# An expert stage rewritten: gate in three steps, engines one to seven tiles apart, weights rounded ahead of the tiles

### What does this kernel compute?

```python
g = t @ gate_w.T + gate_b
vals, idx = jax.lax.top_k(g, K)                       # K = 4 of E = 16
w = jax.nn.softmax(vals, axis=-1) / K
full_w = jnp.zeros((T, E), jnp.float32).at[jnp.arange(T)[:, None], idx].set(w)
h = jnp.einsum('th,ehf->tef', t, w1) + b1             # 192 -> 2 * 192
x_glu, x_lin = jnp.split(h, 2, axis=-1)
x_glu = jnp.minimum(x_glu, LIMIT)
x_lin = jnp.clip(x_lin, -LIMIT, LIMIT)
h = x_glu * jax.nn.sigmoid(ALPHA * x_glu) * (x_lin + 1.0)
y = jnp.einsum('tei,eih->teh', h, w2) + b2            # 192 -> 192
out = jnp.einsum('teh,te->th', y, full_w) * K
```

### Which lines change?

- The gate on VectorE takes one clamp of the linear half (with the 1 added to its bias beforehand), one operation that clamps the other half straight from PSUM and multiplies it in, and the product with the sigmoid. ScalarE's sigmoid reads PSUM unclamped, and its result is limited to the sigmoid of the limit in the last product. The separate clamp of the gated half is gone.
- The engines' steps are set one to seven tiles apart, and each chain of five matmuls puts the two that need the low part last, with the wait for it just ahead of them.
- TensorE reads one expert number per tile, one tile ahead. The hardware loops are unrolled.
- Twelve experts' raw weights pass through six places (four of them in the room of the last two experts' weights) and are rounded ahead of the first tile; the other four follow between the first tiles.
- The scatters of the last four token tiles and the wait for all of them move from the attention block into the expert block. The buffers of the expert tiles lie where the scattered rows were, so that the weights can be rounded while rows are still on their way.
- The row ring is six tiles deep and not four. The final sum is part of the expert block; its buffers lie over the weights.
- The rounding of the expert biases moves from the end of the first attention block into it.

```diff
+LATE = 4
 RAW = 2
+STAGED = 6
+EARLY = 12
+RING = 6
+WIDE = 256 + ROW - D
 ALPHA, LIMIT, EPS = 1.702, 7.0, 1e-5
+SIG_MOST = 1 / (1 + math.exp(-ALPHA * LIMIT))
...
@@ -1411,15 +1422,14 @@
                     nc.gpsimd.tensor_tensor(cum[:, :], cum[:, :], mask[:, n % 2, :], ALU.add).then_inc(s_cum, 1)
 
                 def send_row(n, j):
-                    if not here(n):
+                    if not 0 <= n < NT - LATE:
                         return
                     if j == 0:
                         pool.wait_ge(s_entry, n + 1)
                         pool.wait_ge(s_slot, n + 1)
-                    nc.gpsimd.indirect_dma_start(slots[:, :], bass.IndirectOffsetOnAxis(sloti[:, n, j:j + 1], 0),
-                                                 row[:, n % KEEP, j, :], None).then_inc(s_sc[n % KEEP], 16)
-
-                for c in range(NT + 11):
+                    sr.send(n, j)
+
+                for c in range(NT + 9):
                     normalise(c - 6)
                     send_row(c - 10, 0)
                     send_row(c - 11, 3)
@@ -1430,8 +1440,24 @@
                     power_2(c - 7)
                     weights(c - 9)
                     keep_h(c - 8)
-                for n in range(KEEP):
-                    pool.wait_ge(s_sc[n], 16 * TOPK * ((NT - n + KEEP - 1) // KEEP))
...
+    def send(self, n, j):
+        self.nc.gpsimd.indirect_dma_start(self.slots[:, :], bass.IndirectOffsetOnAxis(self.sloti[:, n, j:j + 1], 0),
+                                          self.row[:, n % KEEP, j, :], None).then_inc(self.scattered[n % KEEP], 16)
+
+    def wait_landed(self, engine):
+        for n in range(KEEP):
+            engine.wait_ge(self.scattered[n], 16 * TOPK * ((NT - n + KEEP - 1) // KEEP))
...
+    def load(self, sp, n, place):
+        sp.dma_start(place, self.a["w12"][n]).then_inc(self.raw_in[staged(n)], 16)
+
+
+def staged(n):
+
+    return n % STAGED if n < E - 2 else n - (E - 2)
+
+
...
+        def raw(n):
+
+            return ew.raw[:, staged(n), :, :] if staged(n) < RAW else later[:, staged(n) - RAW, :, :]
...
             @block.sync
             def _(sp):
+                def load_raw(n):
+                    free = max((m for m in range(n) if staged(m) == staged(n)), default=-1)
+                    wait(sp, s_wl, 2 * (free + 1))
+                    ew.load(sp, n, raw(n))
+
+                for n in range(RAW, E - 2):
+                    load_raw(n)
                 sp.wait_ge(s_base, 1)
+                sr.wait_landed(sp)
...
-                        sp.wait_ge(s_wl, 2 * (n - RAW + 1))
-                        ew.load(sp, n)
+                    wait(sp, s_x, k - RING + 1)
+                    wait(sp, s_kept, 2 * (k - RING + 1))
+                    of_tile = bass.ds(first_slot[k % 8], 128)
+                    sp.dma_start(x[:, k % RING, 0:D], slots[of_tile, 0:D]).then_inc(s_in[k % RING], 16)
+                    sp.dma_start(x[:, k % RING, D:WIDE], slots[of_tile, 128:ROW]).then_inc(s_in[k % RING], 16)
+                    if RING <= k < RING + 2:
+                        load_raw(E - 2 + k - RING)
+
+                for n in range(4):
+                    sp.wait_ge(s_sent[n], 16 * NTILE // 4)
+                view = places[0:T * TOPK, :].rearrange("(p t j) n -> p t j n", t=NT, j=TOPK)
+                for n in range(NC):
+                    sp.dma_start(parts[:, chunk(n), :, :].rearrange("p t j n -> p t (j n)"),
+                                 view[:, chunk(n), :, :].rearrange("p t j n -> p t (j n)")).then_inc(s_in[n], 16)
+                for n in range(NC):
+                    if n % 2 == 0:
...
@@ -1555,130 +1638,141 @@
                 pe.wait_ge(s_own, 1)
                 expert = {}
 
-                def load_experts(i):
-
-                    _, values = nc.values_load_multi_w_load_instructions(
-                        own[0:1, bass.ds(i.n, 8)], engines=[mybir.EngineType.PE], min_val=0, max_val=E - 1,
+                def load_expert(k):
+
+                    if not here(k):
+                        return
+                    expert[k] = nc.values_load(
+                        own[0:1, k:k + 1], engines=[mybir.EngineType.PE], min_val=0, max_val=E - 1,
                         skip_runtime_bounds_check_because="a count of true comparisons, at least 0, limited to E - 1 on the chip")
-                    for d, value in enumerate(values):
-                        expert[i.c - 4 + d] = value
 
...
+                def chain(dst, high, low, low_done, weights):
+
+                    nc.tensor.matmul(dst, high[:, 0:128], weights(0, 128), start=True, stop=False)
+                    nc.tensor.matmul(dst, high[:, 0:128], weights(3, 128), start=False, stop=False)
+                    nc.tensor.matmul(dst, high[:, 128:256], weights(1, 128), start=False, stop=False)
+                    pe.wait_ge(*low_done)
+                    nc.tensor.matmul(dst, low[:, 0:128], weights(0, 128), start=False, stop=False)
+                    return nc.tensor.matmul(dst, low[0:66, 128:256], weights(2, 66), start=False, stop=True)
+
+                def first(k):
+                    if not here(k):
+                        return
+                    if k < E:
+                        pe.wait_ge(s_wl, 2 * (k + 1))
+                    if k == E - 2:
+                        pe.wait_ge(s_bw, 32)
+                    pe.wait_ge(s_xh, k + 1)
+                    wait(pe, s_sig, k - 1)
+                    chain(psF[k % 2][:, 0:2 * I], xh[:, k % 2, :], xl[:, k % 2, :], (s_xl, k + 1),
+                          lambda m, n: w[0:n, bass.ds(expert[k], 1), m, 0:2 * I]).then_inc(s_f, 1)
+
...
+                def second(k):
+                    if not here(k):
+                        return
+                    pe.wait_ge(s_ah, k + 1)
+                    wait(pe, s_out, k - 1)
+                    chain(psY[k % 2][:, 0:D], ah[:, k % 2, :], al[:, k % 2, :], (s_al, k + 1),
+                          lambda m, n: w[0:n, bass.ds(expert[k], 1), m, 2 * I:WCOLS]).then_inc(s_y, 1)
+
+                load_expert(0)
+                pe.wait_ge(s_bw, 16)
+                sr.wait_landed(pe)
+                for bank, lo in [(b, 256) for b in psX + psA] + [(b, D) for b in psY]:
+                    nc.tensor.matmul(bank[:, lo:2 * D], ident[:, :], hall[:, lo:2 * D], start=True, stop=True)
+                for c in range(NTILE + 6):
+                    transpose_a(c - 5)
+                    first(c - 2)
+                    load_expert(c - 1)
+                    transpose_x(c)
+                    second(c - 6)
+
+                for n in range(0, NC, 2):
+                    pe.wait_ge(s_in[n], part_in(n))
                     for m in range(2):
-                        last = nc.tensor.transpose(psX[k.par][:, m * 128:(m + 1) * 128],
-                                                   x[:, k.ring, m * 128:(m + 1) * 128], ident[:, :])
...
+                    if not here(k):
+                        return
+                    act.wait_ge(s_part, k + 1)
+                    wait(act, s_act, k - 1)
+                    nc.scalar.activation(sig[:, k % 2, :], psF[k % 2][:, 0:I], ACT.Sigmoid, scale=ALPHA)\
+                      .then_inc(s_sig, 1)
...
+                nc.scalar.activation(dull[:, :], ident[0:1, 0:1], ACT.Sigmoid)
+                for n in range(EARLY):
                     round_w(n)
-                march(act, body, E, 1, 3)
+                for c in range(NTILE + 7):
+                    if 0 <= c < 2 or 4 <= c < 6:
+                        round_w(EARLY + (c if c < 2 else c - 2))
+                    sigmoid(c - 4)
+                    high_x(c - 1)
+                    weigh(c - 7)
+                    high_a(c - 5)
...
-                low_w(0)
-                for n in range(1, RAW):
+                for n in range(EARLY):
                     low_w(n)
 
...
                 def clamp(k):
-                    if not k.on():
-                        return
-                    dve.wait_ge(s_f, k.n + 1)
-                    wait(dve, s_sig, k.n - 1)
-                    nc.vector.tensor_scalar(glu[:, k.par, :], psF[k.par][:, 0:I], LIMIT, None, ALU.min)\
-                      .then_inc(s_glu, 1)
-                    nc.vector.tensor_scalar(lin[:, k.par, :], psF[k.par][:, I:2 * I], -LIMIT, LIMIT,
+
+                    if not here(k):
+                        return
+                    dve.wait_ge(s_f, k + 1)
+                    nc.vector.tensor_scalar(lin[:, k % 2, :], psF[k % 2][:, I:2 * I], 1 - LIMIT, 1 + LIMIT,
                                             ALU.max, ALU.min).then_inc(s_lin, 1)
 
-                def multiply(k):
-
-                    if not k.on():
-                        return
-                    dve.wait_ge(s_glu, k.n + 1)
-                    dve.wait_ge(s_lin, k.n + 1)
-                    nc.vector.scalar_tensor_tensor(out=lin[:, k.par, :], in0=lin[:, k.par, :], scalar=1.0,
```

(156 more changed lines are left out.)

263 lines of the change are left out of this document (92 added, 171 removed).

### What does the profiler show before the change?

How to read it: one execution, slowest core, us unless ns; L and a number is a source line. 1 busy time by engine, 2 the same in 40 slices (tenths; PEclk the granted TensorE clock), 3 DMA queues, 4 the chain that set the end, 5 groups by cost and what they waited for, 6 DMA issues and landing times. The chain is left out here.

```text
span 1330.5 us, 34209 instructions
## 1 busy us (share of the span) xinstructions
PE 1164.8 (88%) x9432; PEld 957.0 (72%) x9433; DVE 1025.8 (77%) x3146; ACT 822.4 (62%) x2605; POOL 681.6 (51%) x996
## 2 busy tenths in 40 slices
PE   5999999999999959999999985277888888888857
PEld 4787877877878748888888874266666666667644
DVE  4888888888888825899999883377888888787844
ACT  3777777777777637888888862355555555555521
POOL 4556555555565532588888888112333333333330
PEclk8999999999999979999999985557999999999979
DMA  6333334334334425666666651353222232332339
GB/s 219 151 145 153 155 146 172 141 141 178 146 142 166 139 63 144 151 161 171 166 173 164 173 141 57 115 160 120 84 84 84 84 85 85 87 85 84 84 113 394
DMA packets 182476, 183.10 MB, mean 138 GB/s; under 512 B 83909, under 2 KB 162327, under 8 KB 177096
## 3 DMA queue, kind: packets, MB, share of 16 engines
q1 hardware_dynamic: 168968, 154.33, 37.1%
q0 software_dynamic: 13376, 27.17, 5.8%
HBM read 73.06 MB, written 108.37 MB: 136 GB/s over the span
## 5 line engine op out<-in xcount | busy, mean ns | idle before, releaser
L1788 POOL DMA_INDIRECT expert_out<-e_y,e_target x144 | 146.8, 1020 | 295.3 <-ACT e_weight L1644 225.4
L684 POOL TENSOR_SCALAR p_p<-p_p,p_inv 128x256 f32<-128x256 f32 x384 | 194.6, 528 | 2.0
L471 ACT ACTIVATE p_p<-p_psS,p_negmax 128x256 f32<-128x256 f32 x384 | 176.8, 474 | 7.8 <-DVE p_negmax L570 7.7
L1581 PE MATMUL e_psF<-e_w,e_x_high 128*128 x432 | 144.1, 389 | 37.7 <-DVE e_x_low L1728 25.2
L1651 ACT ACTIVATE e_sig<-e_glu 128x192 f32<-128x192 f32 x144 | 52.4, 364 | 193.3 <-DVE e_glu L1736 193.3
L1419 POOL DMA_INDIRECT slot_rows<-l_row,l_sloti x128 | 144.4, 1128 | 31.6 <-issue 29.9
L570 DVE TENSOR_REDUCE p_negmax<-p_psS 128x2 f32<-128x512 f32 x192 | 122.9, 681 | 25.1 <-PE p_psS L376 25.0
L1581 PEld LDWEIGHTS e_psF<-e_w,e_x_high 128*128 128x128 f32 x432 | 76.2, 200 | 65.2 <-issue 65.0
L1581 PE MATMUL e_psY<-e_w,e_act_high 128*128 x432 | 105.8, 316 | 12.9 <-issue 6.3
L682 POOL TENSOR_TENSOR p_idle<-p_inv 128x1 f32<-128x1 f32 x64 | 12.5, 195 | 199.2 <-DVE p_inv L578 199.2
L392 PE MATMUL p_psT<-ident,p_p 128*128 128x128 f32 x768 | 109.4, 279 | 1.8 <-ACT p_pT L492 1.7
(11 more groups left out here) (181 smaller groups left out, 3510.1 us busy)
## 6 DMA issues: line engine op xcount, KB each, us to landing
slot_rows<-p_blank SPq DMA_DIRECT2D x33, 1568.0 KB, 5.7
rel_scratch<-l_sq SPq DMA_DIRECT2D x64, 384.0 KB
e_row<-slot_rows SPq DMA_DIRECT2D x144, 96.0 KB, 1.9
l_bias<-rel_scratch SPq DMA_DIRECT2D x128, 96.0 KB
c_part<-expert_out SPq DMA_DIRECT2D x8, 1536.0 KB, 17.2
e_w_raw<-in_w SPq DMA_DIRECT2D x16, 576.0 KB, 3.7
p_x<-in_xT SPq DMA_DIRECT2D x32, 256.0 KB, 2.7
p_x<-in_xT SPq DMA_DIRECT2D x64, 128.0 KB, 2.9
```

What stands on the lines that cost most here:

```text
L471: last = nc.scalar.activation(p[:, b, j, :], psS[u][:, g, :], ACT.Exp, bias=negmax[:, b, j:j + 1], scale=1.0, accum_out=total[:, b, j:j + 1])
L684: last = nc.gpsimd.tensor_scalar(p[:, b, j, :], p[:, b, j, :], inv[:, b, j:j + 1], 1.0, ALU.mult, ALU.mult)
L1581: last = nc.tensor.matmul(dst, lhsT, weights(m, k), start=q == 0, stop=q == len(parts) - 1)
L1788: nc.gpsimd.indirect_dma_start(places[:, :], bass.IndirectOffsetOnAxis(target[:, k.n:k.n + 1], 0), y[:, k.ring, :], None).then_inc(s_sent[ ...
```

### What were the times without the change?

| | before |
| --- | --- |
| median of 3 runs | 1332.29 us (1332.26 to 1333.44) |
| the profiled execution: its own time | 1332.25 us |
| the profiled execution: its span | 1330.5 us |
| PE busy | 1164.8 us (88%) |
| DVE busy | 1025.8 us (77%) |
| ACT busy | 822.4 us (62%) |
| POOL busy | 681.6 us (51%) |

### Faster or slower?

The edit saved 10.4% of the run time.

The changed kernel takes 1193.38 us (median of 4 runs, 1190.25 to 1198.03) against 1332.51 us for the kernel before: a ratio of 0.8958, 95% interval 0.8925 to 0.899. The profiled execution took 1198.03 us, with a span of 1196.0 us, and is the slowest of the four, so stages are compared within the profiled executions, and kernels by their medians.

A forecast was written before the change was run, and what follows sets the result against it. It took TensorE to set the pace at 2.3 us a tile. Savings of 55 us steady, 27 us first tiles and 3 us end, less 3 us drain, made 82 us, 1250 us; it said 1245, range 1208 to 1280.

The forecast's parts named there:

- That the waits between VectorE and ScalarE would go: Steady expert tiles: setting the engines far apart should remove VectorE's wait of 0.44 us per tile for ScalarE.
- That TensorE would then set the pace: Steady expert tiles: with VectorE's tile at about 2.0 us, TensorE was to be the limit, from 2.16 us a tile.
- At 2.3 us: Steady expert tiles: predicted time per tile, TensorE's 2.16 us and a part of a register read, against 2.74 us before.
- The forecast's 2.0 us for VectorE: Steady expert tiles: VectorE's predicted time per tile once its 0.44 us wait and one clamp are gone.
- The steady gain: Expert stage behind its start: 0.44 us saved on each of some 125 tiles, 55 us.
- The first tiles, 27 us: Start of the expert stage: with 12 experts ready, some 16 tiles take 3.3 us, not about 5, saving 27 us.
- That nothing would be lost ahead of them: Before the expert tiles: rounding hides behind the last row scatters, first row load stays near 846 us, nothing won or lost.
- The end, 3 us: Kernel end: one barrier less and the loading queue itself waiting for landed rows save 3 us.
- The drain of the deeper pipeline: End of the expert stage: draining the deeper pipeline costs 3 us.
- The gate, one clamp less: VectorE's gate in each tile: one clamp of 0.34 us removed, about 0.27 us at its pace of issue.
- The register read: TensorE: 0.98 us stall at each of 144 reads, about 3.1 us a tile, kernel about 1350 us; chance of slower 0.04.

### Why was the prediction right in direction and wrong in size?

The forecast was 1245 us, in a range of 1208 to 1280; the kernel took 1193.4 us, where it had taken 1332.5.

The main cause of the measured outcome is that the engines' steps were set further apart, with the order of the steps that goes with it. With the steps of a tile close together, ScalarE and VectorE, whose queues run in order, formed a loop: sigmoid, rounding of the activations to their high part, their low part, product with the sigmoid, low part of the next rows, clamp, product with the gated half, next sigmoid. With only the old distances and order put back into the changed kernel this loop took 2.61 us and the kernel 1296.2 us, 103 of the 139 us; TensorE (weight loads busy 75%) and VectorE (73%) both had time to spare in it. In the kernel before, one sigmoid followed the other after 2.77 us, through the same engines and, but for the order of the gate's own operations, the same steps. With the steps apart VectorE and TensorE wait for next to nothing (0.5 us in 100), and TensorE works without a gap at 1.89 us a tile, where a tile took 2.74 us before.

- **That the waits between VectorE and ScalarE would go: right.** VectorE's wait of 0.44 us in each tile was named, and it is gone.
- **That TensorE would then set the pace: right. At 2.3 us: wrong, and this is the step that failed.** The forecast took 2.16 us, the time between two closely following tiles in the old trace, for TensorE's own work, and added 0.14 us for a register read. But those 2.16 us still held idle time: the first product of that tile started 0.42 us behind the first of the two transposes ahead of it (1048.47 and 1048.89 in the old trace), where the changed kernel has 0.14 us between such a pair. That is 0.28 of the 0.30 us to the 1.86 us of an undisturbed tile in the changed kernel; what TensorE waited for there the trace does not name. The term should have been 1.89 us. The old profile had a number near it: TensorE's weight loads were busy 68.91 us in 100 us, and 68.91 / 36.5 tiles is 1.89 us. In the changed kernel they are busy 1.85 us a tile, and in the kernels with parts put back 1.84 to 1.93 us, so the number is good to a few per cent. The matmuls' own busy time, 84 us in 100, gives 2.31 us for the same 14 matmuls that fit in 1.89 us afterwards. The Trainium skill, "Perfetto Trace Analysis", section "Identifying the Most-Contended Engine", holds matmul busy time to be no good measure of how close TensorE is to its limit, and names the busy share of the weight loads as one to use instead. This case's traces agree: the weight loads stood at 69% before and at 98% in the steady part after. The forecast's 2.0 us for VectorE was too much as well: it was busy 1.81 us a tile afterwards. With 2.0 us it would itself have set the pace.
- **The steady gain, forecast as 0.44 us over 125 tiles, 55 us, measured 122 us.** It is 0.85 us a tile over 144 tiles. This one term holds more than the whole miss of 52 us; the start below took some back.
- **The first tiles, 27 us: near. That nothing would be lost ahead of them: wrong.** Filling, first tiles and drain took 23.6 us less, but the first row load came 14.5 us later (860.3 us against 845.8) in the profiled execution, so about 9 us were won. From GpSimd's last operation of the attention block to its first of the expert block it took 9.5 us, where it had been 5.0: 4.5 us. The sixteen row scatters that were moved into the expert block came every 1.52 us (22.8 us for 15 steps) and not every 1.27 us: 3.8 us. And moving them, 19.1 us of work at the old pace, ended GpSimd's part of the attention block only 13.9 us earlier (822.2 us against 836.1), because without them it waits there for other engines: 5.1 us. Small steps are the last 1.1 us. Behind that ScalarE waited 5.6 us for the raw weights of the fifteenth expert, and TensorE stood still for 7.2 us and ran at the granted clock of 0.5 for the tiles behind it.
- **The end, 3 us: right in size** (46.6 us before, 43.6 us after; 43.4 to 45.7 us in the kernels with parts put back). The drain of the deeper pipeline, forecast as 3 us, can't be told apart from the first tiles and was not measured by itself; filling, first tiles and drain together took 19.9 us, and 17 to 18 us with the whole tile loop put back.
- **The gate, one clamp less: right in kind, and its worth was measured only behind the distances.** With the old gate alone put back, VectorE's nine operations took 1.99 us and filled it, and the kernel took 1209.5 us, 16 us more. The Trainium skill's page "VectorE: DVE Perf Modes", section "Rules for kernel authors", advises for chained operations to lower their number; the trace agrees, as the one more operation cost 0.10 us a tile once VectorE set the pace.
- **The register read, the way in which the kernel was to come out slower: the cost is real, but not for one number.** One read per tile shows no gap in TensorE's 1.86 us. With reads of eight numbers put back at every fourth tile the kernel took 1232.0 us, 38.6 us more, one gap of 1.07 us for each read. Beside the loop of waits most of that cost is hidden: with distances, gate, chain order and eight-number reads all put back the kernel took 1303.7 us, only 7.6 us more than with the distances alone.
- **The order of the matmuls in each chain of five**, which the forecast did not price, made no difference that the runs can show: 1195.0 us with the old order.

The parts do not add up one by one. Distances, gate and reads each uncover the next limit: 2.61 us for the loop of waits, about 2.17 us with the reads of eight, 1.99 us for VectorE, 1.89 us for TensorE.

### What carries over to other kernels?

When no engine is full in a steady stage, look for a loop of waits that passes through two in-order queues and add up the starts along it: if the sum is the tile's time, try to move steps to other tiles before making any of them shorter. Here moving them was worth 103 us, and one operation less 16 us, once they had been moved. For what comes after the waits are gone, take TensorE's floor from the busy time of its weight loads per tile and not from the distance between matmuls in a trace that still waits. And put the small costs (a register read, one more operation) in order of the limit they set, since each shows in full only when the one above it is gone.

### What did the runs show of the hardware that was not expected?

- A read of eight register values in TensorE's stream left a gap of 1.07 us in its matmuls, which the profile put down to VectorE although the product needed had been started some 2 us before the gap ended, while single reads, one a tile, left none.
- Between GpSimd's last operation of the attention block and its first in the expert block lay 9.47 us, the same in the changed kernel and in all five with parts put back, where the kernel before had 5.00 us with its wait for landed scatters inside. The rate of transfers in it was 0 GB/s (822 to 831 us). What fills it stays open; no run took it apart.
- GpSimd's row scatters of the same size came every 1.45 to 1.53 us in the six kernels that load and round twelve experts' weights beside them (402 GB/s in all at 840 to 850 us of the changed kernel), and every 1.27 us in the kernel before (75 GB/s at 820 to 836 us). That the loads are the reason is not shown: VectorE and ScalarE were over 80% busy in that stretch, too, against 13% and 2%, and no run parts the two.
